# Three passes over the tiles of a weight unit in place of three matmuls tile by tile

### What is the reference?

```python
# layer 0 (F = 2752); lora_add adds the adapters picked by itok
gate = lora_add(einsum('bnh,fh->bnf', x, W_gate), x, A_gate, B_gate)
up   = lora_add(einsum('bnh,fh->bnf', x, W_up), x, A_up, B_up)
act  = silu(gate) * up
x = x + lora_add(einsum('bnf,hf->bnh', act, W_down), act, A_down, B_down)
# layer 1: w_eff (1024 x 1024) from weight, codebook, scale and a low-rank delta
x = x + x @ w_eff.T
```

### What does the change do?

`unit` goes over its tiles three times: first high by high for all tiles, then high by low, then, after a wait for `w_split`, low by high. Its callers wait for `w_rounded` ahead of it where they waited for `w_split`. The calls of `wait` (for `x_split` of a tile) stand in the first pass, those of `mark` (which counts `x_used`) in the third. The first two units of the kernel (`first_units`) and the adapters' products stay as they were.

```diff
-            def unit(slot, out_ap, moving, start=True, stop=False, tiles=KT, wait=None, mark=None):
+            def unit(slot, out_ap, moving, split, start=True, stop=False, tiles=KT, wait=None, mark=None):
+
+                def one(w, k, m, first, last):
+                    cols = slice(k * P, (k + 1) * P)
+                    return mm(out_ap, w[0:m.shape[0], slot, cols], m, start=first, stop=last)
 
                 for k in range(tiles):
                     if wait:
                         wait(k)
-                    m_hi, m_lo = moving(k)
-                    n = m_hi.shape[0]
-                    cols = slice(k * P, (k + 1) * P)
-                    last = three(out_ap, w_hi[0:n, slot, cols], w_lo[0:n, slot, cols], m_hi, m_lo,
-                                 start and k == 0, stop and k == tiles - 1)
+                    one(w_hi, k, moving(k)[0], start and k == 0, False)
+                for k in range(tiles):
+                    one(w_hi, k, moving(k)[1], False, False)
+                pe.wait_ge(w_split, split)
+                for k in range(tiles):
+                    last = one(w_lo, k, moving(k)[0], False, stop and k == tiles - 1)
                     if mark:
                         mark(k, last)
                 return last
...
             def up(base, c, k):
-                pe.wait_ge(w_split, base + c + 1)
-                unit(c % SLOTS, up_ps[k % 2][:, :], x_moving).then_inc(unit_done, 1)
+                pe.wait_ge(w_rounded, base + c + 1)
+                unit(c % SLOTS, up_ps[k % 2][:, :], x_moving, base + c + 1).then_inc(unit_done, 1)
...
                 for o in range(HT):
-                    pe.wait_ge(w_split, base + o + 1)
+                    pe.wait_ge(w_rounded, base + o + 1)
...
-                        unit(o % SLOTS, out_ps[o % 2][:, :], x_moving, stop=True, wait=wait if o == 0 else None,
+                        unit(o % SLOTS, out_ps[o % 2][:, :], x_moving, base + o + 1, stop=True, wait=wait if o == 0 else None,
                              mark=mark if o == HT - 1 else None).then_inc(unit_done, 1)
```

More of the change, by code:

```diff
@@ L1320, in gate @@
             def gate(base, c, q, k):
-                pe.wait_ge(w_split, base + c + 1)
+                pe.wait_ge(w_rounded, base + c + 1)
                 pe.wait_ge(prod_done, q + 1)
-                unit(c % SLOTS, gate_ps[k % 2][:, :], x_moving).then_inc(unit_done, 1)
+                unit(c % SLOTS, gate_ps[k % 2][:, :], x_moving, base + c + 1).then_inc(unit_done, 1)
             def up(base, c, k):
-                pe.wait_ge(w_split, base + c + 1)
-                unit(c % SLOTS, up_ps[k % 2][:, :], x_moving).then_inc(unit_done, 1)
+                pe.wait_ge(w_rounded, base + c + 1)
+                unit(c % SLOTS, up_ps[k % 2][:, :], x_moving, base + c + 1).then_inc(unit_done, 1)
             def lora_pair(k, n_b):
@@ L1352, in next_units @@
                 base = g * U_FFN
-                pe.wait_ge(w_split, base + (U_G0 + 1))
+                pe.wait_ge(w_rounded, base + (U_G0 + 1))
                 pe.wait_ge(prod_done, g * FT + 1)
-                unit(U_G0 % SLOTS, gate_ps[0][:, :], x_moving,
+                unit(U_G0 % SLOTS, gate_ps[0][:, :], x_moving, base + (U_G0 + 1),
                      wait=lambda k: pe.wait_ge(x_split, g * KT + (k + 1))).then_inc(unit_done, 1)
@@ L1420, in ffn @@
                         n = g * HT + it * 4 + jj
-                        pe.wait_ge(w_split, base + it * 12 + (c + 1))
+                        pe.wait_ge(w_rounded, base + it * 12 + (c + 1))
                         if s == 0:
                             pe.wait_ge(evac_done, n + 1)
-                        last = unit(c % SLOTS, out_ps[jj % 2][:, :], lambda k: act_moving(s * KT + k), start=s == 0,
+                        last = unit(c % SLOTS, out_ps[jj % 2][:, :], lambda k: act_moving(s * KT + k), base + it * 12 + (c + 1), start=s == 0,
                                     tiles=min(KT, NT - s * KT))
@@ L1457, in second @@
                             unit(o % SLOTS, (out_ps[o % 2], gate_ps[0])[h][:, cols], lambda k: (x_hi[:, k, cols], x_lo[:, k, cols]),
-                                 stop=True).then_inc(unit_done, 1)
+                                 base + o + 1, stop=True).then_inc(unit_done, 1)
                     else:
-                        unit(o % SLOTS, out_ps[o % 2][:, :], x_moving, stop=True, wait=wait if o == 0 else None,
+                        unit(o % SLOTS, out_ps[o % 2][:, :], x_moving, base + o + 1, stop=True, wait=wait if o == 0 else None,
                              mark=mark if o == HT - 1 else None).then_inc(unit_done, 1)
```

### Where does the old version spend its time?

How to read it: one execution, slowest core, us unless ns; L and a number is a source line. 1 busy time by engine, 2 the same in 40 slices (tenths; PEclk the granted TensorE clock), 3 DMA queues, 4 the chain that set the end, 5 groups by cost and what they waited for, 6 DMA issues and landing times.

```text
span 1765.0 us, 27990 instructions
## 1 busy us (share of the span) xinstructions
PE 1753.1 (99%) x8209; PEld 1465.4 (83%) x8209; DVE 1493.1 (85%) x2934; ACT 665.1 (38%) x895; POOL 157.9 (9%) x292
## 2 busy tenths in 40 slices
PE   8999999999999999999999999999999999999999
PEld 6788888888888888888888888888888888888887
DVE  7899897988988898988988898898988898896553
ACT  5433444324433344325433344225433343322221
POOL 5000000010000001011000001011000000000000
PEclk9999999999999999999999999999999999999999
DMA  7755545454555545455555545455545445445553
GB/s 204 221 181 169 165 148 161 156 174 143 184 164 170 176 124 183 158 160 157 177 169 170 164 136 180 148 167 167 150 140 157 136 138 184 149 143 191 190 191 102
DMA packets 161557, 288.75 MB, mean 164 GB/s; under 512 B 18122, under 2 KB 99546, under 8 KB 161098
## 3 DMA queue, kind: packets, MB, share of 16 engines
q1 hardware_dynamic: 149034, 256.69, 45.1%
q0 software_dynamic: 12448, 31.33, 7.3%
HBM read 266.39 MB, written 43.84 MB: 176 GB/s over the span
## 4 chain that ended last, share of the span: by engine, by line
PE 97%; SPq 1%; DMA 1%; issue 0%; DVE 0%; ACT 0%; DVEq 0%
PE gate_ps L1277 9%; PE gate_ps L1278 9%; PE gate_ps L1279 9%; PE up_ps L1277 8%; PE up_ps L1279 8%; PE up_ps L1278 8%; PE t_wide L1277 6%; PE t_wide L1279 6%; PE out_ps L1277 6%; PE t_wide L1278 6%; PE out_ps L1279 6%; PE out_ps L1278 6%; PE up_ps L1307 2%; PE gate_ps L1307 2%; PE t_wide L1408 1%; PE gate_ps L1408 1%
## 5 line engine op out<-in xcount | busy, mean ns | idle before, releaser
L616 ACT ACTIVATE w_hi<-w_raw 128x1024 fp32r<-128x1024 f32 x320 | 340.7, 1066 | 771.6 <-PE up_ps L1279 207.8
L874 DVE TENSOR_TENSOR w_lo<-w_raw,w_hi 128x1024 fp32r<-128x1024 f32 x298 | 363.8, 1222 | 127.2 <-ACT w_hi L616 123.3
L995 DVE COPY_PREDICATED room<-q_mask,code_ps 128x256 f32<-128x256 uint8 (+1 forms) x840 | 361.8, 480 | 2.9
L1277 PE MATMUL gate_ps<-x_both,w_hi 128*128 128x512 f32 (+1 forms) x712 | 281.6, 395 | 1.1 <-DVE x_both L881 1.0
L1279 PE MATMUL gate_ps<-x_both,w_lo 128*128 128x512 f32 (+1 forms) x712 | 278.6, 391 | 0.0
L1278 PE MATMUL gate_ps<-x_both,w_hi 128*128 128x512 f32 (+1 forms) x712 | 278.3, 391 | 0.0
L989 DVE TENSOR_SCALAR q_mask<-room,thr 128x256 uint8<-128x256 f32 (+1 forms) x840 | 271.6, 364 | 0.7
L1277 PE MATMUL up_ps<-x_both,w_hi 128*128 128x512 f32 x672 | 261.9, 390 | 0.6 <-DVE w_lo L933 0.6
L1279 PE MATMUL up_ps<-x_both,w_lo 128*128 128x512 f32 x672 | 261.5, 389 | 0.0
L1278 PE MATMUL up_ps<-x_both,w_hi 128*128 128x512 f32 x672 | 261.5, 389 | 0.0
L616 ACT ACTIVATE b_stack<-b_raw 96x1024 fp32r<-96x1024 f32 (+1 forms) x119 | 111.4, 936 | 140.8 <-PE out_ps L1279 70.1
(11 more groups left out here) (178 smaller groups left out, 2415.8 us busy)
## 6 DMA issues: line engine op xcount, KB each, us to landing
w_raw<-w_in SPq DMA_DIRECT2D x267, 512.0 KB, 3.9
b_raw<-bgu_gathered SPq DMA_DIRECT2D x258, 128.0 KB, 2.5
w_raw<-weff_scratch SPq DMA_DIRECT2D x32, 512.0 KB, 4.1
bgu_gathered<-bgu_in SPq DMA_DIRECT2D x24, 352.0 KB
x_scratch<-x POOLq DMA_DIRECT2D x32, 256.0 KB, 3.7
out<-x SPq DMA_DIRECT2D x31, 256.0 KB, 2.2
ad_gathered<-ad_in SPq DMA_DIRECT2D x32, 192.0 KB
w_raw<-ad_gathered SPq DMA_DIRECT2D x12, 512.0 KB, 3.5
```

The source lines that it names most:

```text
L616: return nc.scalar.activation(dst, src, ACT.Copy)
L874: done = nc.vector.tensor_tensor(by_tile(w_lo, c % SLOTS), raw_by_tile(c, last), f32(by_tile(w_hi, c % SLOTS)), ALU.subtract)
L995: add(lambda: nc.vector.copy_predicated(target, q_mask[:, 2 * (i % 3) + chain, 0:width], code_of.to_broadcast([P, width])), after=0, befor ...
L1277: mm(out_ap, w_hi_ap, m_hi, start=start, stop=False)
```

### How fast was the old version?

| what | before |
|---|---|
| median of three runs | 1767.55 us (1765.78 to 1767.89) |
| the profiled execution, its own time | 1766.59 us |
| span of the profile | 1765.0 us |
| TensorE matmul busy | 1753.1 us (99%) |
| TensorE weight loads busy | 1465.4 us (83%), beside the matmuls |
| VectorE busy | 1493.1 us (85%) |
| ScalarE busy | 665.1 us (38%) |
| chain that ended last | TensorE 97% of the span |
| mean granted TensorE clock | 0.998 of full speed |

### What was predicted before the run?

TensorE was taken to bound the kernel throughout, its matmuls busy for 99% of the span. No gain, and about 5.4 us lost at each of three second-layer boundaries, 16 us in all: 1767.55 + 16 gives 1784 us, range 1778 to 1791 us.

### Did it help?

The edit cost 1.8% of the run time.

| what | before | after |
|---|---|---|
| median of four runs | 1767.72 us (1765.78 to 1769.90) | 1799.34 us (1797.29 to 1801.53) |
| ratio to before | 1 | 1.0181, 95% interval 1.0169 to 1.0193 |
| span of the profile | 1765.0 us | 1795.7 us |
| mean granted TensorE clock | 0.998 | 0.992 |

The kernel became 31.6 us slower, with the same instructions on TensorE. From the page after: the busy time of each engine with its instructions, and the chain that ended last, by engine.

A forecast was written before the change was run, and what follows sets the result against it.

The forecast's parts named there:

- No gain from awaiting the split later: Waits for a weight's split: only 1.0 and 0.6 us, in the unchanged first units, so no gain expected.
- The hand-over in the second layer: Between second-layer groups: eighth x tile ready about 2.9 us later, wanted at 1633.02 instead of 1636.19; TensorE loses about 5.4 us.
- At each of the three boundaries of the second layer: The loss of about 5.4 us was counted at three second-layer group boundaries, 16 us in all.
- The clock in the range only: Granted clock falling in the second-layer boundary gaps: named as reason for the range's upper end, 1791 us.
- The other side: Rival: matmuls follow more closely, 5 ns less in each of some 6,900, saving 34 us to 1750 us; chance of faster 0.03.

### Why was the prediction wrong?

The kernel became slower, as forecast, but by 31.6 us where 16 us were forecast, outside of the range up to 1791 us.

**The main cause.** In three passes a unit uses all eight x tiles in its first third, and lets go of none before its last third. Where x changes between groups, TensorE therefore waits for the new x tiles, at six boundaries, and its clock often falls at the wait. With the units at those boundaries alone put back to the old order, and three passes everywhere else, the kernel took 1768.46 us, the time of before within 0.1%.

**No gain from awaiting the split later: right.** The prediction read from the trace that no unit but the first two of the kernel, which were not changed, waited for a weight's split. The kernel with three passes away from the boundaries was at ratio 1.000.

**The hand-over in the second layer: the mechanism right, the waiting a little smaller.** The prediction said that the eighth x tile would come late by the whole delay of the freeing, and be wanted 3.2 us sooner, 5.4 us at each of three boundaries. (Its own terms give 5.3; the 16 us stay.) The trace after shows 4.83 us each, 14.5 us in all. The tiles were freed as late as forecast: ScalarE began to round the first one 3.0 us later in the last unit than before. But ScalarE's rounding was not all that VectorE's splits had waited for. In the trace before VectorE was still splitting a weight and began with x 1.27 us after ScalarE (1628.43 against 1627.16):

```profile
1627.29 1.23 DVE L874 TENSOR_TENSOR w_lo<-w_raw,w_hi 128x1024 fp32r<-128x1024 f32 x1 [0.32 <-ACT w_hi L616]
```

In the trace after that split was long done and VectorE began 0.66 us behind ScalarE (1639.08 against 1638.42). Its seven splits took 4.30 us both times, so the eighth tile came 2.4 us later in place of 2.9.

**"At each of the three boundaries of the second layer": the step that failed.** There are three more, at the starts of groups in the first layer, where the first gate unit waits tile by tile for x as well. They were left out as if x were ready there long before. In the trace before, VectorE has the last split of x done 3.8 us into that unit, 1 us before the old order wanted it; the new order wants it 1.59 us into it. That made three losses of 2.3 us by waiting, about 6.8 us, none of which is in the sum. An engine that never makes another wait can still be close to it: the waits before showed nothing of that 1 us, only VectorE's timeline did.

**The clock in the range only: the other part of the miss.** The prediction named the granted clock as a reason for the upper end of the range and gave it no term. It took some 9.6 us: at four of six waits the clock fell to its lower level (a mean of 0.55 to 0.60 over 4 us), which cost 1.7 to 2.75 us each time. With useless matmuls in the waits of the second layer the kernel took 1793.47 us, the clock stayed at 1.00 there, and the loss per boundary went from 7.3 to 7.6 us down to 5.0 us. The trace before had shown the price: behind its longest wait, of 3.3 us at 52 to 55.4 us, the clock was down at 0.50 to 0.62 for more than 5 us. In stretches of the profile before (us, PE, PEld, DVE, ACT, POOL, clock, DMA share, GB/s):

```profile
52.00:55.40 3.40, 0.13 (x1) 0.00 (x1) 3.06 (x4) 2.30 (x4) 0.00 (x0) 0.83 0.82 217
55.40:58.00 2.60, 2.60 (x10) 2.50 (x11) 2.60 (x8) 1.05 (x1) 0.00 (x0) 0.50 0.60 205
58.00:62.00 4.00, 4.00 (x12) 3.10 (x12) 4.00 (x12) 0.26 (x2) 0.00 (x0) 0.62 0.74 244
```

So 14.5 us of waiting that was forecast as 16, 6.8 us of waiting at boundaries that were not counted, and about 9.6 us of lower clock. It took both of the missing terms to pass 1791 us: without the first layer's boundaries the loss is 22.4 us, which gives 1790 us, and without the lower clock 21.4 us, which gives 1789 us.

**Early wanting and late freeing.** With only the wanting put back (first units of a group tile by tile) 7 us of loss were left, 5.4 us of them at the boundaries; with only the freeing put back (last units tile by tile), 23 us; with both, none. So wanting the tiles early was the larger part: it alone makes waits of 1.8 to 2.2 us at all six boundaries, and behind most of those the clock fell too. Freeing them late alone makes waits of 1.2 us at three boundaries, and behind these it did not.

**The other side.** The rival that the prediction named, matmuls that follow each other 5 ns more closely in the new order, did not come: they still start 0.227 us apart (16 in 3.62 us).

### What carries over to other kernels?

An order of work within a unit also sets when its inputs are first wanted and last used. Before loops are exchanged, look for each operand that is replaced on the way, in every place of the program where it is replaced, and compare the time at which it is ready with the new time at which it is wanted; a producer that is never waited for may be ready only just in time. On a kernel bound by TensorE, price a new wait of a few microseconds with the slower matmuls behind it as well, from a wait that the trace already has. Here the passes could stay everywhere but in the units at the boundaries, with nothing won by them.

### What did the runs show of the hardware?

The granted clock fell at most waits in which TensorE stood idle for 1.8 to 2.2 us, and not at all of the same length: at four of five in the changed kernel (its sixth wait for x, of 1.3 us, left the clock up), at five of six with only the last units of the second layer's groups tile by tile, where one line of the program shows both (2.34 or 3.67 us for nine matmuls after 2.21 us of waiting), and at all four that the filled gaps left. It fell at none of the waits of 1.2 to 1.7 us in these profiles. The page "TensorE: Matmul & The Clock Gate" of the Trainium skill, in its section on the HAM clock gate, says that the slow state is the default and that activity lifts it. The trace agrees: the clock came back to 1.00 within some 6 us after the matmuls began again, and did not leave it where useless matmuls filled the wait.

A wait of 1.4 to 2.2 us in the second layer's first group shows once in each profile of the four experiments and in neither of before and after, also in the kernel that is as fast as before. TensorE waits there until VectorE has added the last sum of an accumulator bank into `x` (line 1132), and VectorE was itself held by the store of an earlier sum to `out`: for 5.7 to 6.5 us, against 4.05 us before and 3.91 us after. What makes that store land later stays open.
